# Second cross attention: six context slices, casts and fold moved, keys stacked before the queries

### Which function is being tuned?

```python
def _L1_xattn_ref(x, y, Wq, bq, Wkv, bkv, Wo, bo):
    b, l, d = x.shape
    m = y.shape[1]
    h = N_HEADS                      # 16
    dh = d // h                      # 16
    q = (jnp.einsum('bld,ed->ble', x, Wq) + bq).reshape(b, l, h, dh)
    kv = (jnp.einsum('bmc,ec->bme', y, Wkv) + bkv).reshape(b, m, h, 2 * dh)
    k, v = (kv[..., :dh], kv[..., dh:])
    scale = 1.0 / jnp.sqrt(jnp.asarray(dh, x.dtype))
    att = jax.nn.softmax(jnp.einsum('blhd,bmhd->blmh', q, k) * scale, axis=2)
    out = jnp.einsum('blmh,bmhd->blhd', att, v).reshape(b, l, d)
    return jnp.einsum('bld,ed->ble', out, Wo) + bo

x = x + _L1_xattn_ref(_layernorm(x, axis=-1), ctx_768, L1_xattn_Wq, ...)
```

### What was edited?

- The context's low halves are taken in six slices (534 columns each, three to the first part and three to the second) instead of four of a half part, in the last six tiles of a batch. The two parts have semaphores of their own and are loaded each by itself; the loads of batch 1's context are issued in the stage before.
- ScalarE's casts move from the tiles 2, 3, 4, 5 of a batch to the tiles 1, 3, 4, 5.
- The fold's product is put into the last 128 columns of a bank of `pK`, for which the keys' pieces become 384, 406, 406 and 405 columns wide. It comes after the turned scores, and its eviction after the first part of the exponents; the first value product of a batch takes the ordinary place.
- Ahead of the first tile four key pieces of batch 0 come before the queries; two stacks of keys are issued before the stacks of queries. The last four value pieces of batch 0 move beside tile 0, and batch 1's first twelve pieces go beside the tiles 1 to 6, its last four beside tile 7. An activation with the exponent function on one column is put ahead of all of ScalarE's work.
- The load of the next layer's weights is issued one batch later.

```diff
             def _(sp):
-                load_context(sp, d, early, 0)
+                for b in range(2):
+                    for part in range(2):
+                        load_context(sp, d, early, b, part)
...
-NSPLIT = 4
+NSPLIT = 6
+THIRD = 534
...
         self.hl = [Parts(sb, "x1_ctx0", False)]
-        self.ctx_in, self.begun, self.cast, self.split, self.wparts = (
-            sem("x1_" + n) for n in ("ctx_in", "begun", "cast", "split", "wparts"))
+        self.a_in, self.b_in, self.begun, self.cast, self.split, self.wparts = (
+            sem("x1_" + n) for n in ("a_in", "b_in", "begun", "cast", "split", "wparts"))
...
-def load_context(sp, d, c, b):
-    sp.dma_start(c.stA[:, :], d["ctxT"][bass.ds(b, 1), 0:P].rearrange("o p c -> (o p) c")).then_inc(c.ctx_in, 16)
-    for s in (0, 64):
-        sp.dma_start(c.stB[s:s + 64, :], d["ctxT"][bass.ds(b, 1), P:DC].rearrange("o p c -> (o p) c")).then_inc(c.ctx_in, 16)
-def high_context(eng, c, b, o, part):
-    hi, src = ((o.ah, c.stA), (o.bh, c.stB))[part]
-    eng.wait_ge(c.ctx_in, (b + 1) * 48)
+def load_context(sp, d, c, b, part):
+    if b > 0:
+        sp.wait_ge(c.split, 1 + (b - 1) * NSPLIT + 3 * (part + 1))
+        sp.wait_ge(c.cast, 1 + (b - 1) * 4 + 2 * (part + 1))
+    if part == 0:
+        sp.dma_start(c.stA[:, :], d["ctxT"][bass.ds(b, 1), 0:P].rearrange("o p c -> (o p) c")).then_inc(c.a_in, 16)
+    else:
+        for s in (0, 64):
+            sp.dma_start(c.stB[s:s + 64, :], d["ctxT"][bass.ds(b, 1), P:DC].rearrange("o p c -> (o p) c")).then_inc(c.b_in, 16)
+def context_arrived(eng, c, b, part):
+    if part == 0:
+        eng.wait_ge(c.a_in, (b + 1) * 16)
+    else:
+        eng.wait_ge(c.b_in, (b + 1) * 32)
     eng.sem_inc(c.begun, 1)
-    return hi[:, 0:M], src[:, :]
...
-    hi, lo, src = ((o.ah, o.al, c.stA), (o.bh, o.bl, c.stB))[n // 2]
-    s = slice(0, HALF) if n % 2 == 0 else slice(HALF, M)
-    pool.wait_ge(c.cast, 1 + b * 2 + n // 2 + 1)
+    part, third = n // 3, n % 3
+    hi, lo, src = ((o.ah, o.al, c.stA), (o.bh, o.bl, c.stB))[part]
+    s = slice(THIRD * third, min(THIRD * third + THIRD, M))
+    pool.wait_ge(c.cast, 1 + b * 4 + part * 2 + min(third + 1, 2))
...
-    for part in range(2):
-        pool.tensor_copy(*high_context(pool, c, b, o, part)).then_inc(c.cast, 1)
+    for part, (hi, src) in enumerate(((o.ah, c.stA), (o.bh, c.stB))):
+        context_arrived(pool, c, b, part)
+        pool.tensor_copy(hi[:, 0:M], src[:, :]).then_inc(c.cast, 2)
...
         rinv = sb("x1_rinv", [P, 2])
+        warm = sb("x1_warm", [P, 1])
...
         pU = pUF[:, 0:65]
-        pF = pUF[:, 128:128 + KC * NQ].rearrange("p (n i) -> p n i", n=KC)
+        pF = pK[:, 0, BANK - KC * NQ:BANK].rearrange("p (n i) -> p n i", n=KC)
...
-        KEYS = ((0, 402), (402, 400), (802, 400), (1202, M - 1202))
+        KEYS = ((0, 384), (384, 406), (790, 406), (1196, M - 1196))
...
-        def beside(t, half):
-            i = 2 * (t % PAIRS) + half
-            return i if t < T2 and i < NP else None
+        def beside(b, t, half):
+            h, p = b + t // PAIRS, t % PAIRS
+            if h == 0 and p == 0:
+                return [(0, NKP + 4 + 2 * half + i) for i in range(2)]
+            if h == 0 and p < PAIRS - 1:
+                return [(1, 2 * (p - 1) + half)]
+            if h == 0:
+                return [(1, NP - 4 + 2 * half + i) for i in range(2)]
+            return [(h + 1, 2 * p + half)] if h < B - 1 and t < T2 else []
...
                         n, j = p // 4, p % 4
-                        if p == PAIRS - 1 and not first and not last:
-                            next_context(b + 2)
+                        if p == 5 and not first and not last:
+                            load_context(sp, d, c0, b + 2, 0)
...
                             sp.dma_start(ks[32 * r:32 * r + 32, p, 0:M + 1], src[32 * j:32 * j + 32, n, 0:M + 1]).then_inc(ks_in[p], 16)
-                def next_context(b):
-                    sp.wait_ge(split, 1 + b * NSPLIT)
-                    sp.wait_ge(cast, 1 + b * 2)
-                    load_context(sp, d, c0, b)
-                next_context(1)
+                    if not first and not last:
+                        load_context(sp, d, c0, b + 2, 1)
                 sp.dma_start(ks[SHIFT:P, :, :].rearrange("p a c -> p (a c)").bitcast(F32), d["x1_ones"]).then_inc(ones_in, 16)
+                stack_keys(0, True, False, range(0, 2))
...
                     stack_queries(j)
-                    stack_keys(0, True, False, range(j, j + 1))
-                next_context(2)
-                stack_keys(0, True, False, range(4, PAIRS))
-                load_weights(m, d, sp, "a1")
+                    stack_keys(0, True, False, range(j + 2, j + 3))
+                stack_keys(0, True, False, range(6, PAIRS))
+                for part in range(2):
+                    load_context(sp, d, c0, 2, part)
...
                     stack_keys(b, False, False)
+                    if b == 1:
+                        load_weights(m, d, sp, "a1")
...
                         par = t // PAIRS
-                        if not last and 3 <= t % PAIRS < 3 + NSPLIT:
-                            low_context(pool, c0, b + par + 2, hl[par], t % PAIRS - 3)
+                        if not last and PAIRS - NSPLIT <= t % PAIRS:
+                            low_context(pool, c0, b + par + 2, hl[par], t % PAIRS - (PAIRS - NSPLIT))
...
                         pe.wait_ge(split, 1 + (b + 1) * NSPLIT)
-                        pe.wait_ge(cast, 1 + (b + 1) * 2)
+                        pe.wait_ge(cast, 1 + (b + 1) * 4)
+                    if i == 6:
+                        pe.wait_ge(f_done, 1 + max(b - 1, 0) * KC)
...
                                 pe.wait_ge(kv_lo, 1 + (b + par + 1) * NP)
-                                pe.wait_ge(f_done, 1 + (b + par) * KC)
...
                         pe.wait_ge(u_done, 1 + k0 + (par + 1) * PAIRS)
+                        if b + par + 1 < B - 1:
+                            pe.wait_ge(kv_lo, 1 + (b + par + 2) * NP + 4)
...
                     def beside_piece(t, half):
-                        i = beside(t, half)
-                        par = t // PAIRS
-                        if i is not None and not (last and par > 0):
-                            piece(b + par + 1, (par + 1) % 2, i, pK[:, i % 2, :], 1)
-                        elif last and t >= PAIRS and (t, half) != (PAIRS, 0):
+                        for bb, i in beside(b, t, half):
+                            piece(bb, bb % 2, i, pK[:, i % 2, :], 1)
+                        if last and t >= PAIRS and (t, half) != (PAIRS, 0):
                             pe.wait_ge(kv_lo, 1 + B * NP)
-                            keep_busy(pe, m, pK[:, half, :], 7)
+                            keep_busy(pe, m, pK[:, 1, :], 7)
...
                                 scores(t, j)
-                        if least <= t - 3 and (t - 3) % PAIRS == PAIRS - 1:
-                            fold_rows((t - 3) // PAIRS)
                         valued = least <= t - 2 < T2
-                        first_pair = (t - 2) % PAIRS == 0
-                        if valued and not first_pair:
+                        if valued:
...
                             turned_scores(t - 1, 0)
+                        if least <= t - 3 and (t - 3) % PAIRS == PAIRS - 1:
+                            fold_rows((t - 3) // PAIRS)
                         beside_piece(t, 0)
-                        if valued and first_pair:
-                            values(t - 2, 0)
...
+                for i in range(4):
+                    piece(0, 0, i, RING[i], 4)
...
                     mm.then_inc(q_mm, 1)
-                for i in range(NP):
+                for i in range(4, NKP):
                     piece(0, 0, i, RING[i % 5], 4)
-                pe.wait_ge(kv_lo, 1 + NP)
+                for i in range(NKP, NKP + 4):
+                    piece(0, 0, i, pK[:, i % 2, :], 1)
+                pe.wait_ge(kv_lo, 1 + NKP)
...
                     def beside_piece(t, half):
-                        i = beside(t, half)
-                        par = t // PAIRS
-                        if i is not None and not (last and par > 0):
-                            if i == NKP:
-                                act.wait_ge(av_done, 1 + k0 + par * PAIRS)
-                            piece(b + par + 1, (par + 1) % 2, i, pK[:, i % 2, :], True)
+                        for bb, i in beside(b, t, half):
+                            if i == NKP and bb > 0:
+                                act.wait_ge(av_done, 1 + (bb - 1) * PAIRS)
+                            piece(bb, bb % 2, i, pK[:, i % 2, :], bb > 0)
...
+                        hi, src = ((hl[par].ah, c0.stA), (hl[par].bh, c0.stB))[part]
+                        s = slice(HALF, M) if half else slice(0, HALF)
...
                             act.wait_ge(kv_mm, 1 + (b + par + 1) * NP)
-                            o, src = high_context(act, c0, b + par + 2, hl[par], part)
```

(49 more changed lines are left out.)

### Where does the old version spend its time?

One profiled execution on the slowest core, in us unless ns is written; L12 is line 12 of the kernel. 1 busy time (PEld: TensorE's weight loads), 2 busy tenths in 40 slices (PEclk: granted clock), 3 DMA queues, 4 the chain that ended last, 5 costly groups with the idle time before them and its releaser, 6 DMA issues. The chain is left out here.

```text
span 1074.1 us, 24967 instructions
## 1 busy us (share of the span) xinstructions
PE 985.8 (92%) x10080; PEld 695.2 (65%) x10085; DVE 647.7 (60%) x1409; ACT 585.1 (54%) x918; POOL 640.1 (60%) x363
## 2 busy tenths in 40 slices
PE   6779999999999999997998988799999999999987
PEld 2247777777777777775556655566666666777564
DVE  4635555555555555542377575677877877864776
ACT  4545555555555555552362524667777776642656
POOL 5247777777777777642031744589878878774000
PEclk9899999999999999998999999899999999999999
DMA  9179999999999998771400208743454342302000
GB/s 329 46 128 179 173 168 181 179 165 181 178 168 182 180 170 154 129 129 29 148 25 2 62 1 195 207 117 91 119 121 124 79 124 56 83 13 85 1 2 20
DMA packets 243701, 126.75 MB, mean 118 GB/s; under 512 B 223186, under 2 KB 224611, under 8 KB 242403
## 3 DMA queue, kind: packets, MB, share of 16 engines
q1 hardware_dynamic: 243586, 125.16, 55.9%
HBM read 48.81 MB, written 0.52 MB: 46 GB/s over the span
## 5 line engine op out<-in xcount | busy, mean ns | idle before, releaser
L423 POOL TENSOR_TENSOR pl<-prob,ph 128x1604 bf16<-128x1604 f32 x64 | 206.6, 3229 | 129.4 <-ACT ph L545 129.4
L1360 POOL TENSOR_TENSOR x_low<-x_prob 128x1024 bf16<-128x1024 f32 (+1 forms) x128 | 198.9, 1575 | 69.8 <-ACT x_prob L1560 66.0
L538 ACT ACTIVATE prob<-pS,nmax 128x1604 f32<-128x1604 f32 x64 | 102.3, 1598 | 200.7 <-DVE nmax L578 200.7
L501 PE MATMUL pU<-ctx_nh,pth 128*128 128x192 bf16 (+1 forms) x832 | 205.6, 247 | 4.9 <-DMA ptl<-pl 4.9
L501 PE MATMUL pU<-ctx_nh,ptl 128*128 128x192 bf16 (+1 forms) x832 | 205.4, 247 | 0.0
L501 PE MATMUL pU<-ctx_nl,pth 128*128 128x192 bf16 (+1 forms) x832 | 205.3, 247 | 0.0
L473 PE MATMUL pS<-ctx_ah,quA 128*128 128x400 bf16 (+1 forms) x512 | 152.1, 338 | 9.4 <-ACT prob L538 6.1
L571 DVE TENSOR_REDUCE mx<-pS 128x1 f32<-128x802 f32 x128 | 127.2, 994 | 24.7 <-PE pS L481 13.4
L588 DVE TENSOR_SCALAR u<-pU,rinv 128x192 f32<-128x192 f32 x64 | 26.7, 418 | 148.2 <-PE pV L509 146.3
L545 ACT ACTIVATE ph<-prob 128x1604 bf16<-128x1604 f32 x64 | 98.6, 1540 | 5.9
L473 PEld LDWEIGHTS pS<-ctx_ah,quA 128*128 128x128 bf16 x512 | 50.3, 98 | 61.3 <-issue 23.2
(11 more groups left out here) (438 smaller groups left out, 2321.3 us busy)
## 6 DMA issues: line engine op xcount, KB each, us to landing
x_ks<-x_kh SPq DMA_DIRECT2D x128, 100.1 KB, 2.2
stN<-in_ctxn SPq DMA_DIRECT2D x24, 288.0 KB, 3.5
x_ks<-x_kl SPq DMA_DIRECT2D x64, 100.1 KB, 2.2
x_stA<-in_ctxT SPq DMA_DIRECT2D x8, 800.5 KB, 5.7
x_stB<-in_ctxT SPq DMA_DIRECT2D x16, 400.2 KB, 7.4
stA<-in_ctxT SPq DMA_DIRECT2D x8, 400.5 KB, 4.0
stA<-in_ctxT SPq DMA_DIRECT2D x8, 400.0 KB, 4.0
stN<-in_ctxn SPq DMA_DIRECT2D x8, 384.0 KB, 3.9
```

The lines of the kernel that those rows point to most:

```text
L423: pool.tensor_tensor(pl[:, k, 0:M0], prob[:, k, :], ph[:, k, 0:M0], ALU.subtract).then_inc(lo_done, 1)
L501: mm = pe.matmul(pU[:, 0:DC], pr[0:w, k, n, :], cx[0:w, n, :], start=(n == 0 and a == 0), stop=(n == MC - 1 and a == 2))
L538: act.activation(prob[:, k, :].rearrange("p (n c) -> p n c", n=4), banks[:, :, 0:KW], ACT.Exp, bias=nmax[:, k:k + 1], scale=SCALE, accum_o ...
L1360: pool.tensor_tensor(low[:, k, chunks, :], prob[:, k, chunks, :], high_bits(k, chunks), ALU.subtract).then_inc(low_done, 1)
```

### How fast was the old version?

| | |
|---|---|
| median of 3 runs | 1074.96 us (1072.99 to 1078.09) |
| the profiled execution | 1075.99 us, span 1074.1 us |
| PE busy | 985.8 us (92%) |
| PEld busy | 695.2 us (65%) |
| DVE busy | 647.7 us (60%) |
| ACT busy | 585.1 us (54%) |
| POOL busy | 640.1 us (60%) |
| mean granted TensorE clock | 0.978 |

### What did the forecast say?

In the second cross attention three engines were taken as near their limit, the slowest changing from tile to tile. Gains of 14 + 6 + 4 = 24 us, all on the path, gave 1051 us, range 1041 to 1062.

### Faster or slower?

Run time went up by 1.4%.

The changed kernel takes 1090.36 us (median of 4 runs, 1088.37 to 1093.94) against 1075.39 us of the kernel before on the same chip: ratio 1.0142, 95% interval 1.0106 to 1.0178. It is slower by 15 us, or 1.4%; 1051 us had been forecast, with a range of 1041 to 1062.

What follows compares the result with a forecast made beforehand.

Steps and rivals of the forecast that it cites:

- The first exponent comes 6 us earlier.: At the start: stacking after four key pieces, early table load and four fewer value pieces bring it from 675.13 to about 669.
- The queries come later: At the start: the queries, now behind four key pieces, come later; no size given, 6 us gain still expected there.
- The first eight tiles gain 4 us.: First eight tiles: 42.17 us falls to 38 without the second wait for stacked keys, a gain of 4 us.
- Eight tiles in 35.0 us, 14 us gained.: Eight tiles with slices: thinner slices, moved fold and casts cut 37.82 to some 35.0 us; 5 x 2.8 = 14 us gained.
- The part on the slices: Tiles with a slice: thirds instead of halves cut one from about 1.7 to 1.2 us; GpSimd needs about 4.2 us.
- the way to the other side: Sixth slice loses 3 us at each of seven changes, late query copies 6 us at the start: no gain, about 1078 us.

### Why was the prediction wrong?

**The main cause.** The kernel got slower by 15 us (1090.36 against 1075.39) because the start, the stretch from the stage's table load to the first exponent, grew from 34.38 to 49.12 us, and 12.2 of those 14.7 us hang on one load. The change puts ScalarE's first cast of batch 2's context into tile 1, ahead of the first exponent in ScalarE's order, and puts that context's load behind all stacks in SyncE's order. It was issued at 684.68 us, took 7.4 us to land, and ScalarE stood still for 10.10 us. With this load alone issued early the start took 36.88 us and the kernel 1079.10 us, 1.0022 of the kernel before. The other 2.0 of the 12.2 us are work ahead of the cast that was quicker in that trace; with the load in its late place they would only have lengthened the wait, as they did in the kernel with the fold alone put back (11.41 us of wait, a start of 48.42 us).

**"The first exponent comes 6 us earlier."** This step failed. It counted the waits that the change removes, and both did go: ScalarE's 6.84 us for stacked keys and the 1.28 us table load. It did not follow the two moved things, cast and load, to where they meet: both stand in the diff, and neither was put into the sum. Even without that wait, with the load early, the start was 36.88 us, 2.5 us longer than before the change. Whoever removes a wait on an engine that works in order must look for what the next instruction in that order waits for.

**"The queries come later", without a price.** Their low copies began 3.4 us later, behind four key pieces, and a further 3.7 us were lost in these copies on VectorE: 6.48 us instead of 2.74, since batch 1's context was loaded a stage early and GpSimd worked at once, beside them. The first scores came 29.36 us after the table load, 3.9 us later than before the change. With GpSimd held back until the copies were done all four took 0.75 us each and the first scores came 4.3 us earlier. The Trainium skill, in "SBUF — State Buffer", section "Who interferes with whom", says that a VectorE instruction with two inputs in SBUF contends with a GpSimd instruction that reads SBUF; its section "SBUF: two separate sides" says of such a pair that the one that starts first has the shared port for its whole instruction and the other is fully blocked. The trace agrees that the two contend: one copy took 4.49 us and ended 0.5 us behind GpSimd's last instruction, and three took 0.74. In the length of the block the measurement differs, as it lasted over the ends of more than one instruction of GpSimd.

**TensorE's clock was in no term.** TensorE stood idle for 6.14 us, until VectorE had done the low halves of four key pieces, which stand behind the late low copies of the queries, and its granted clock was 0.50, 1.2 of its 2.4 GHz, in the 5.6 us that followed. In the kernel before it was 1.00 through the same part of the stage. It was 0.50 again in the first tile, behind ScalarE's wait: this tile took 5.98 us, and 5.12 at a clock of 1.00 in the kernel with the load early.

**"The first eight tiles gain 4 us."** They gained 1.1 us (42.17 to 41.09). The second wait for stacked keys (4.01 us, in a tile of 8.22) is gone, as forecast, but the tile beside which four value pieces are now made and the one behind it take 7.43 and 5.81 us instead of 4.72 each. With the load early the first eight tiles took 39.88 us, so 1.2 us of the shortfall belong to the same load, 0.9 of them in the first tile, which ran at the granted clock of 0.50.

**"Eight tiles in 35.0 us, 14 us gained."** They took 37.8 us, 0.2 us gained in all. The part on the slices was right in mechanism: a third took 1.20 us as estimated, and three of the four tiles bound by GpSimd fell from about 4.73 to between 4.22 and 4.29 us, the fourth from 4.66 to 4.53, by 1.52 us together. What failed was the change of batch, taken as if the fold, the late value product and the cast would cease to cost anything. The fold now waits 0.93 us for VectorE to leave the bank of a piece and pushes a piece and half of the scores back: a 6.41 us tile. In the eight tiles that have no slices and no casts the same fold cost 1.36 us (36.18 instead of 34.82). With the fold in its old bank and place, and the first value product too, eight tiles took 36.41 us and the kernel 1081.73 us, so the new arrangement cost 1.4 us in a batch, all of the gain there. The remaining 1.4 us above 35.0 lie mostly in the 5.55 us tile before the change of batch, where the next batch's first piece waits 1.17 us for the sixth slice. That was named in the prediction as the way to the other side, but it isn't removed by an earlier slice: with that slice 1.2 us ahead the tile still took 5.32 us, as the same matmul also waits for VectorE's last value piece, which was done only 0.2 us before the slice had been.

**The range and the chances.** The prediction's way to the other side was "the gain is gone", 1078 us, by the sixth slice and the late query copies. Both happened: TensorE waited 1.17 us in a batch for the slice, where 3 had been put, and the copies came later. But the main cause, the late load, was not among them, so this way to the other side was not the one that the kernel took. 1078 us lies within 0.5% of the kernel before, an outcome that was given 5%; a slower kernel was given 2%.

**What stays open.** The early load and the held-back GpSimd can't simply be added: the load needs the slices that GpSimd makes, and the stacks of queries stand behind it in SyncE's order, so that with both (and the old fold) the kernel took 1080.95 us, its first scores waiting 12.33 us. An order in which both gains hold was not run. That the start would then be near 33 us is only argued, and so is the cost of the four key pieces ahead of the queries. The early load with the old fold, and GpSimd left as it is, was not run either. An estimate from the two traces is 1071 us, below the kernel before: 1079.10 less the 6.8 and 1.3 us that the old fold gave back in the tiles 8 to 56. 

### What carries over to other kernels?

When a diff moves a consumer one step earlier and its transfer one step later, put both on one time line before anything is summed: an engine that works in order passes the wait on to all behind it, here 10 us on to the first exponent. A gain in one engine's bound tiles must be carried over the whole period: here 1.52 us gained in four tiles were lost again, all but 0.02 us (37.80 against 37.82), in the three tiles around a change of batch. And a wait that two engines end 0.2 us apart gives back 0.2 us when one of them is freed.

### What did the runs show of the hardware?

A VectorE instruction on two SBUF inputs may be blocked for longer than one instruction of GpSimd: the long copy began at 658.41 us, while GpSimd ended one slice at about 658.9 and another at about 660.0 us (three slices in 3.51 us from 656.55 on) and then worked until 662.36 us. The copy took 4.49 us instead of 0.74 and ended at 662.90 us, after the last of them, though three of GpSimd's instructions ended while it ran. These ends are estimates from the rows, and whether the copy moved a part of its data in between the traces don't show.

TensorE's granted clock fell to 0.50 in idle stretches of the start. In the changed kernel TensorE had almost no work for 6.14 us before 666.58 us; the clock was 1.00 until about 665.5 us and back at 1.00 at about 672.3 us. With the load early the idle stretch was as long (6.15 us, to 666.18 us), but the clock was 0.50 from about 662.5 to 669.2 us. So the same idle stretch ahead of the same work left 5.6 us of it at the lower level in one trace and 3.0 us in the other.
